# A two-layer graph kernel: VectorE's order in layer 2, and a second buffer for the probabilities

**Profiler page.** One profiled execution on the slowest core, in us unless ns is written; L12 is line 12 of the kernel. 1 busy time (PEld: TensorE's weight loads), 2 busy tenths in 40 slices (PEclk: granted clock), 3 DMA queues, 4 the chain that ended last, 5 costly groups with the idle time before them and its releaser, 6 DMA issues.

```text
span 369.7 us, 7235 instructions
## 1 busy us (share of the span) xinstructions
PE 322.7 (87%) x2524; PEld 245.9 (67%) x2524; DVE 243.7 (66%) x560; ACT 182.5 (49%) x258; POOL 71.6 (19%) x94
## 2 busy tenths in 40 slices
PE   0979998999999999997899998879878988798754
PEld 0868787999999989964467665456546654565633
DVE  3796888888887889564547644774477447746551
ACT  1645898888888883335441244224422442244400
POOL 1572234222222221120002200201002002011010
PEclk9988999999999999999899999999999999999978
DMA  7943345333323342004788676757676667572550
GB/s 222 387 173 114 115 132 211 115 115 113 113 113 113 113 128 101 0 2 149 198 218 160 182 202 184 183 153 205 184 171 170 199 184 164 171 204 71 128 144 14
DMA packets 77136, 55.65 MB, mean 151 GB/s; under 512 B 67776, under 2 KB 72768, under 8 KB 73280
## 3 DMA queue, kind: packets, MB, share of 16 engines
q1 hardware_dynamic: 77120, 55.45, 50.8%
HBM read 36.57 MB, written 2.10 MB: 105 GB/s over the span
## 4 chain that ended last, share of the span: by engine, by line
issue 56%; PE 32%; DVE 5%; ACT 2%; DMA 2%; POOL 1%; SPq 1%; POOLq 0%; DVEq 0%; ACTq 0%
PE ps_o L395 19%; PE ps_s L388 7%; PE ps_t L422 2%; PE ps_t L429 2%; DMA bk_s<-in_bk 2%; DVE inc L706 1%; DVE inc L796 1%; ACT mask L557 1%; PE ps_t L365 1%; PE ps_t L407 1%; POOL rstd L310 1%; DVE t_lo L716 1%; ACT t_hi L563 1%; DVE mask L785 1%; ACT sign L551 1%
## 5 line engine op out<-in xcount | busy, mean ns | idle before, releaser
L395 PE MATMUL ps_o<-v_split,t_hi 128*128 128x256 f16 x512 | 87.4, 278 | 6.9 <-DMA t_lo<-p_lo 6.9
L672 ACT ACTIVATE adj_s<-adj_s,exp_bias 128x2048 f32<-128x2048 f32 x16 | 32.0, 2002 | 111.6 <-DVE exp_bias L902 111.6
L395 PE MATMUL ps_o<-x_split,t_hi 128*128 128x256 f16 x480 | 82.5, 274 | 0.2
L310 POOL TENSOR_TENSOR rstd<-var_eps,minus_half 128x1 f32<-128x1 f32 x32 | 32.2, 1006 | 218.4 <-DVE var_eps L731 218.4
L395 PE MATMUL ps_o<-v_split,t_lo 128*128 128x256 f16 x256 | 71.0, 277 | 0.0
L505 PE MATMUL ps_s<-xt_hi,yt_hi 128*128 128x512 f16 x128 | 49.4, 386 | 21.3 <-DVE chunk_max L890 21.3
L395 PE MATMUL ps_o<-x_split,t_lo 128*128 128x256 f16 x240 | 65.7, 274 | 0.0
L395 PEld LDWEIGHTS ps_o<-v_split,t_hi 128*128 128x128 f16 x512 | 50.9, 100 | 17.0 <-DVE z L724 4.6
L716 DVE TENSOR_TENSOR t_lo<-ps_s,t_hi 128x512 f16<-128x512 f32 x64 | 43.5, 686 | 19.1 <-ACT t_hi L563 19.0
L395 PEld LDWEIGHTS ps_o<-x_split,t_hi 128*128 128x128 f16 x480 | 46.6, 98 | 6.4 <-DVE t_lo L716 0.8
L926 DVE TENSOR_TENSOR yt_lo<-y_t,yt_hi 128x256 f16<-128x256 f16 (+1 forms) x16 | 6.7, 425 | 66.1 <-ACT yt_hi L661 66.1
(11 more groups left out here) (86 smaller groups left out, 415.9 us busy)
## 6 DMA issues: line engine op xcount, KB each, us to landing
adj_s<-in_adj SPq DMA_DIRECT2D x30, 1024.0 KB, 4.9
adj_s<-in_adj SPq DMA_DIRECT2D x4, 512.0 KB, 6.8
xs<-in_x SPq DMA_DIRECT2D x4, 512.0 KB, 8.4
out<-out_t SPq DMA_DIRECT2D x16, 128.0 KB, 2.3
wq_s<-in_wq SPq DMA_DIRECT2D x1, 256.0 KB, 5.4
wk_s<-in_wk SPq DMA_DIRECT2D x1, 256.0 KB, 5.6
wv_s<-in_wv_t SPq DMA_DIRECT2D x1, 256.0 KB, 9.6
t_hi<-p_hi SPq DMA_TRANSPOSE x16, 3.7
```

What stands on the lines that cost most here:

```text
L310: nc.gpsimd.tensor_tensor(rstd[:, :], var_eps[:, :], minus_half[:, :], ALU.pow).then_inc(rstd_done, 1)
L395: last = nc.tensor.matmul(ps_o[b][:, 0:D], left[:, j, :], right[:, j, c:c + D], start=(j == 0 and a == 0), stop=(j == NT - 1 and a == 2))
L672: nc.scalar.activation(prob, score, ACT.Exp, scale=2.0, bias=exp_bias[:, :], accum_out=den[:, :]).then_inc(exp_done, 1)
```

**Timings so far.**

| what | value |
|---|---|
| time, median of 3 | 368.37 us (367.45 to 370.06) |
| the profiled execution: time, span | 371.46 us, 369.7 us |
| TensorE (PE) busy | 322.7 us, 87% |
| VectorE (DVE) busy | 243.7 us, 66% |
| ScalarE (ACT) busy | 182.5 us, 49% |
| GpSimd (POOL) busy | 71.6 us, 19% |
| DMA queue of the data, share of 16 engines | 50.8% |

**Computes.**

```python
# layer 1
head = (adj > 0) / max(sqrt(sum((adj > 0)**2, axis=-1)), 1e-12)
inc  = adj + head
x = layernorm(x + (inc @ x) / sum(inc, axis=-1))
# layer 2
q = x @ Wq.T + bq;  k = x @ Wk.T + bk;  v = x @ Wv.T + bv
attn = softmax(q @ k.T / sqrt(256) + adj + adj, axis=-1)
x = layernorm(x + attn @ v)
```

**Change tried.** On VectorE a step of layer 2 begins with the layer norm of tile t-3 (`attend`, up to the variance), ahead of the low part of y for the next tile. `prob_lo` of tile t-1 stands behind the first score chunk instead of ahead of it, and `out_tile` behind the third chunk instead of the second. The probabilities alternate between two buffers, the old one and `inc[0]`, which layer 1 has done with; so ScalarE's exponential of tile t waits for the low part of tile t-2 instead of t-1.

```diff
         score = adj_s[:, RING - 2, :]
-        prob = adj_s[:, RING - 1, :]
...
         inc = [sb(f"inc{i}", [P, N]) for i in range(2)]
+        prob = [adj_s[:, RING - 1, :], inc[0][:, :]]
...
                 if not first:
                     act.wait_ge(den_r_done, t)
-                    act.wait_ge(p_lo_done, t)
+                if not isinstance(t, int) or t >= 2:
+                    act.wait_ge(p_lo_done, t - 1)
                 act.wait_ge(bias_done, t + 1)
-                nc.scalar.activation(prob, score, ACT.Exp, scale=2.0, bias=exp_bias[:, :],
+                nc.scalar.activation(prob[b], score, ACT.Exp, scale=2.0, bias=exp_bias[:, :],
                                      accum_out=den[:, :]).then_inc(exp_done, 1)
...
-                nc.scalar.copy(p_hi[b][:, :], prob).then_inc(p_hi_done, 1)
+                nc.scalar.copy(p_hi[b][:, :], prob[b]).then_inc(p_hi_done, 1)
...
-                nc.vector.tensor_tensor(p_lo[b][:, :], prob, p_hi[b][:, :], ALU.subtract).then_inc(p_lo_done, 1)
+                nc.vector.tensor_tensor(p_lo[b][:, :], prob[b], p_hi[b][:, :], ALU.subtract).then_inc(p_lo_done, 1)
 
             def layer2_step(t, b, z=True, y=True, reuse=True):
 
+                if z:
+                    attend(t - 3, 1 - b)
                 if y:
                     y_lo_tile(t + 1, 1 - b)
-                if z:
-                    attend(t - 3, 1 - b)
                 row_sum(t - 1)
-                prob_lo(t - 1, 1 - b)
                 for c in range(NG):
                     score_chunk(t, b, c)
-                    if z and c == 1:
+                    if c == 0:
+                        prob_lo(t - 1, 1 - b)
+                    if z and c == 2:
                         out_tile(t - 3, 1 - b, reuse)
                 softmax_bias(t)
```

**Estimate beforehand.** The prediction took a ring through VectorE and ScalarE to bound layer 2. Shortening its turn from 12.30 to 10.9 us over ten steady steps saves 13.9 us: 368.4 - 13.9 gives 354.5 us, range 351.5 to 361.5 us.

**After the run.** The edit saved 4.5% of the run time.

The kernel takes 352.14 us in the median of four executions (351.84 to 352.40), against 368.38 us for the kernel before. The ratio is 0.9554, with a 95% interval of 0.9518 to 0.9590: 16.2 us less. The profiled execution took 352.40 us, with a span of 350.6 us.

What follows compares the result with a forecast made beforehand.

Steps and rivals of the forecast that it cites:

- The ring sets the pace: Layer 2: no engine is full; VectorE and ScalarE waiting by turns set 12.30 us a turn, and TensorE's waits follow.
- The layer norm goes into idle time, 1.39 us a step: VectorE, layer 2: the layer norm moves into the 4.79 us wait for ScalarE, making the turn 10.9 us.
- The low probabilities behind the first chunk save nothing: VectorE, layer 2: their 2.31 us stay inside the ring, only one chunk later.
- an earlier start of TensorE's next first chunk: TensorE, layer 2: it may begin that chunk 2.3 us earlier, then meets waits at later chunks it can mostly hide.
- Ten steady steps gain 13.9 us: Layer 2's steady steps: the shorter turn, 10.9 instead of 12.30 us, saves 13.9 us over ten steps.
- The step ahead of them and the last one add little: Layer 2's ends: TensorE is busy throughout the step before; the last one's layer norm already runs in idle time.
- A late transpose takes the gain back: Low probabilities' 3.7 us transpose collides with adj's 5.1 us load; time stays near 369 us, or about 361 if smaller.

**Why the prediction was right, and where a term was short.**

The main cause of the 16.2 us is that the layer norm of the finished tile left the ring of VectorE and ScalarE. The ring is the loop in which VectorE finishes the scores of a tile, waits for ScalarE's exponentials and high parts, and then does the work up to the next tile's scores. With that move alone the kernel took 350.09 us; with everything but that move it took 369.96 us, against 368.46 us for the kernel before in the same session.

**The ring sets the pace: right.** The prediction had a turn of 12.30 us in which VectorE waits 4.79 us for ScalarE and then works without a gap, and TensorE's wait as its effect. With the low probabilities moved, two buffers, and the layer norm left in place, TensorE waited for its score banks at two places of a step instead of one, 1.8 us a step instead of 1.7, and the time did not fall.

**The layer norm goes into idle time, 1.39 us a step: right.** The steady step fell by 1.36 us, from 12.32 to 10.96 us, and VectorE's wait from 4.6 to 4.8 us to 2.6 to 3.0 us. ScalarE's share of the turn stayed, 4.76 and 4.82 us. The product that the layer norm needs was done in time: VectorE did not wait for it in the ten steady steps after the change.

**The low probabilities behind the first chunk save nothing: right, and they cost a little.** With only the layer norm moved, the low probabilities in their old place and one buffer, a steady step took 10.81 us instead of 10.96 us. The prediction credited the move with an earlier start of TensorE's next first chunk. VectorE does read the first chunk earlier, by 2.0 us instead of the 2.3 us of the prediction, but a steady step does not wait for it: without the move TensorE waited 0.3 us in ten steps. The first chunk's waits are given by register values on VectorE. Ahead of the move they could be settled while the 2.3 us of the low probabilities ran; behind it they follow the 0.16 us reciprocal, and a gap opens, 0.30 us with the layer norm in its old place. That the register work is what fills this gap is argued, not shown.

**Ten steady steps gain 13.9 us: right as far as it went.** From 206.03 to 329.03 us before, 123.00 us, and from 203.47 to 312.83 us after, 109.36 us: 13.64 us less.

**The step ahead of them and the last one add little: wrong, the term of the sum that was short.** The layer norm stood in the ring in twelve steps, and the sum counted ten. The step in front fell from 11.84 to 10.51 us, 1.33 us, almost as much as a steady one. There the prediction took a TensorE that is busy throughout for the engine that sets the pace. Windows of that step, before and after (busy us and instructions of PE, PEld, DVE, ACT and POOL, then the granted clock, the DMA share, GB/s):

```profile
194.19:206.03 11.84, 11.84 (x88) 8.32 (x85) 7.09 (x19) 4.30 (x4) 2.59 (x1) 1.00 0.85 192
```

```profile
192.96:203.47 10.51, 10.51 (x75) 7.14 (x73) 7.13 (x19) 4.30 (x4) 0.55 (x1) 1.00 0.79 207
```

TensorE was indeed busy for all of the 11.84 us, but it is so for all of the 10.51 us as well: that its row is full did not keep the step from getting shorter. VectorE waited only for ScalarE in it (4.48 us before, 3.10 us after, at the step's end), so the ring set the pace there too. The step behind the ten, which the sum left out, fell from 11.71 to 10.48 us, 1.23 us (from y's low part to the next low probabilities). The last step fell from 9.81 to 9.20 us, 0.61 us: there the first chunk, which needs only the finished exponential, is read while ScalarE still makes the high part. With the layer norm moved alone that step stayed at 9.81 us, and with two buffers alone too; with everything but the layer norm moved it fell to 9.19 us. So this is what the move of the low probabilities brings. The first two steps gave 0.34 us, nearly all in the second (10.57 to 10.24 us); that step took 10.25 us with two buffers alone and 10.57 us with the layer norm alone, so this part is the second buffer's. Together 13.64 + 1.33 + 1.23 + 0.61 + 0.34 = 17.15 us, which is the stretch from 177.12 to 159.97 us.

**The time came out at 352.1 us and not 354.5 us, inside the range, in part by luck.** Layer 2, from its first step to the last low probabilities, gained 3.25 us more than forecast, and 1.2 us of that went at the start: layer 2 began at 172.54 us, in a second trace of the kernel before at 171.38 us. The spans of these two, 366.6 and 350.6 us, differ by 17.18 - 1.16 - 0.02 = 16.0 us. The change touches nothing ahead of layer 2, and the start also differs by 2.05 us between two traces of the same kernel, so I count it to no part of the change. Likewise 1.9 of the 2.4 us by which the trace with only the layer norm moved is shorter than that of the whole change lie at the start: there layer 2 began at 170.61 us. Only 0.5 us of them lie in the stretch of layer 2. Why the start differs is open. The four executions of each of these two kernels lie within 0.6 us of each other, so it is not the chance of one execution.

**A late transpose takes the gain back: did not happen.** The load of adj took 6.5 us to land instead of 5.0 to 5.1 us and the transposes 3.7 us as before, and the product waited for none of them in the steady steps. The slower landing goes with the move of the low probabilities: with everything but the layer norm moved it was 6.7 us, with the layer norm alone 4.9 us.

**What to carry to other kernels.**

Look for the ring first, the engines that wait for each other by turns, and ask of each operation on it whether its inputs have long been ready: such an operation belongs into the ring's own idle time. The wait of the busiest engine can be only the ring's echo, and a busy engine need not set the pace; giving that engine its buffer back sooner gained nothing in a steady step here, and a second buffer at most 1.6 of 16.2 us. When a gain per step is multiplied, count the steps from the first to the last in which the operation stood on the ring, the ragged ones at both ends too.

**What the runs showed of the hardware.**

Two executions of one kernel differed by 3.1 us in span, nearly all of it outside the changed stretch. Windows from 9 to 29 us of the two traces of before, the first and then the second (busy us and instructions of PE, PEld, DVE, ACT and POOL, then the granted clock, the DMA share, GB/s):

```profile
9.00:29.00 20.00, 17.38 (x106) 14.87 (x107) 16.78 (x33) 12.10 (x16) 11.90 (x7) 0.88 0.71 264
```

```profile
9.00:29.00 20.00, 16.80 (x116) 14.16 (x117) 17.27 (x35) 11.93 (x16) 11.90 (x7) 1.00 0.71 263
```

The granted clock was 0.88 in one and 1.00 in the other, with ten matmuls fewer recorded in the first. At the end of the first trace the clock fell behind an idle stretch of TensorE (windows, the same columns):

```profile
352.80:357.00 4.20, 0.31 (x2) 0.28 (x3) 2.87 (x10) 0.00 (x0) 0.62 (x2) 0.81 0.91 214
357.00:362.50 5.50, 5.50 (x29) 3.92 (x28) 0.41 (x1) 0.00 (x0) 0.48 (x1) 0.52 0.09 27
```

TensorE was busy for 0.31 of 4.20 us, waiting for the last transpose, and then ran its product at 0.52, near the lower level of 1.2 GHz. With the second buffer alone the same product ran at 1.00 (windows, the same columns):

```profile
353.80:359.30 5.50, 5.40 (x48) 4.62 (x48) 0.57 (x3) 0.00 (x0) 0.55 (x1) 1.00 0.08 28
```

From its first matmul to VectorE's read of it this product took 8.24 us in the first trace of before and 5.53 us here. These 2.71 us are nearly all of the difference between the times behind the last low probabilities, 19.15 and 16.40 us. In the second trace of before the clock was 0.70 over 5.6 us of that product, and 18.07 us were left behind the last low probabilities. The start does not go by this clock alone: with the layer norm moved alone it was 0.91 between 9 and 29 us, lower than in the second trace of before, and layer 2 began earliest there.

GpSimd's power of one element per row took 0.55 us or 2.66 us. Its timeline in the first trace of before:

```profile
256.98 2.66 POOL L310 TENSOR_TENSOR rstd<-var_eps,minus_half 128x1 f32<-128x1 f32 x1 [11.66 <-DVE var_eps L731]
269.39 0.55 POOL L310 TENSOR_TENSOR rstd<-var_eps,minus_half 128x1 f32<-128x1 f32 x1 [9.75 <-DVE var_eps L731]
```

VectorE's low probabilities started at 256.95 us in the first case, 0.03 us ahead of it, and at 269.41 us in the second, 0.02 us behind it. The Trainium skill, "SBUF — State Buffer", section "Who interferes with whom", says that a VectorE instruction with two SBUF inputs contends with a GpSimd instruction that reads SBUF, and that the order of issue decides which of them waits. On GpSimd's side the trace agrees: the power takes 2.1 us longer, about the 2.29 us of the subtraction, only where that came first. Of the other side little is seen: in the second case the low probabilities took 2.31 us and began 0.02 us late. After the change the power has idle time of VectorE to itself and always takes 0.55 us in layer 2. It was worth nothing: with everything but the layer norm moved, GpSimd was rid of the long ones too (57.0 us busy instead of 71.6), and the kernel was no faster.
